# Four fused graph layers on one core: a pass's head is 16 groups instead of 24, and its last ring is unrolled

**Profile.** How to read it: one execution, slowest core, us unless ns; L and a number is a source line. 1 busy time by engine, 2 the same in 40 slices (tenths; PEclk the granted TensorE clock), 3 DMA queues, 4 the chain that set the end, 5 groups by cost and what they waited for, 6 DMA issues and landing times.

```text
span 3413.0 us, 70217 instructions
## 1 busy us (share of the span) xinstructions
PE 2457.0 (72%) x11640; PEld 1743.4 (51%) x11641; DVE 2094.2 (61%) x7308; ACT 1557.6 (46%) x4317; POOL 2298.0 (67%) x2379
## 2 busy tenths in 40 slices
PE   0888888898998997666666666665656666666565
PEld 0666666666666544444444444543444444444443
DVE  7766676767767524566666666664355555555556
ACT  1655655656655314666666666661122222222222
POOL 4677777777777203777777777774777777777770
PEclk9999999999999996677777777775576777777776
DMA  3455555555566782222222222221212122112111
GB/s 122 88 108 107 105 106 105 104 105 106 108 133 134 175 286 63 53 54 54 54 54 54 54 54 53 54 54 47 53 53 53 52 52 53 52 52 52 53 52 25
DMA packets 279216, 272.90 MB, mean 80 GB/s; under 512 B 203798, under 2 KB 220704, under 8 KB 278816
## 3 DMA queue, kind: packets, MB, share of 16 engines
q0 software_dynamic: 75264, 154.29, 20.8%
q1 hardware_dynamic: 203680, 116.24, 13.3%
HBM read 203.75 MB, written 66.61 MB: 79 GB/s over the span
## 4 chain that ended last, share of the span: by engine, by line
PE 35%; POOL 25%; issue 21%; DMA 8%; DVE 6%; ACT 2%; DVEq 1%; ACTq 1%; POOLq 0%; SPq 0%; PEldq 0%
POOL work L538 25%; PE bank L970 15%; PE bank L946 9%; DMA work<-node_table,stage 8%; PE bank L1147 4%; PE bank L1011 2%; PE bank L975 2%; PE bank L1007 1%; PE bank L953 1%; DVE agg L614 1%; PE bank L1074 1%; DVE agg L1414 1%; ACT stage L690 1%; DVE work L1327 0%; DVEq L654 0%
## 5 line engine op out<-in xcount | busy, mean ns | idle before, releaser
L538 POOL DMA_INDIRECT work<-node_table,stage x2352 | 2287.1, 972 | 1035.0 <-issue 835.5
L946 PE MATMUL bank<-work 128*128 128x140 f32 (+1 forms) x4704 | 1154.7, 365 | 754.7 <-DMA work<-node_table,stage 328.1
L946 PEld LDWEIGHTS bank<-work 128*128 128x128 f32 x4704 | 840.0, 236 | 1020.7 <-issue 462.9
L970 PE MATMUL bank<-agg 128*128 128x350 f32 (+1 forms) x2352 | 826.0, 464 | 0.0
L1329 DVE TENSOR_SCALAR work<-iota,key 128x140 f32<-128x140 f32 x1580 | 409.4, 300 | 351.2 <-issue 276.3
L665 ACT ACTIVATE agg<-iota,agg 128x128 f32<-128x128 f32 x1580 | 540.2, 390 | 170.0 <-issue 129.7
L683 ACT ACTIVATE agg<-bank 128x350 f32 x784 | 372.2, 475 | 523.1 <-PE bank L975 290.3
L1361 DVE TENSOR_TENSOR agg<-agg,bank 128x140 f32 (+1 forms) x1176 | 335.7, 285 | 401.0 <-PE bank L946 379.3
L970 PEld LDWEIGHTS bank<-agg 128*128 128x128 f32 (+1 forms) x2352 | 370.2, 171 | 118.9 <-issue 6.6
L675 ACT ACTIVATE agg<-agg,cols 128x256 f32<-128x256 f32 (+1 forms) x790 | 401.6, 508 | 29.5
L690 ACT ACTIVATE stage<-src 128x4 int32 (+1 forms) x588 | 115.4, 196 | 649.1 <-PE bank L946 647.6
(11 more groups left out here) (167 smaller groups left out, 1500.5 us busy)
## 6 DMA issues: line engine op xcount, KB each, us to landing
adjacency_weights<-agg SPq DMA_DIRECT2D x245, 240.0 KB
agg<-adjacency_weights SPq DMA_DIRECT2D x30, 1280.0 KB, 5.9
work<-node_table,stage POOLq DMA_INDIRECT x2352
agg<-in_logits SPq DMA_DIRECT2D x1, 3920.0 KB, 15.3
node_table<-work SPq DMA_DIRECT2D x48, 64.0 KB
out<-x SPq DMA_DIRECT2D x6, 256.0 KB
node_table<-hb SPq DMA_DIRECT2D x4, 320.0 KB
agg<-adjacency_weights SPq DMA_DIRECT2D x5, 132.5 KB, 2.5
```

What stands on the lines that cost most here:

```text
L538: return pool.indirect_dma_start(dst, None, table, bass.IndirectOffsetOnAxis(ap=index, axis=0))
L946: last = pe.matmul(ps[:, 0:n], msg[:, s, :], oh[:, s % (OHRING * GT), 0:n], start=(j == 0), stop=(j == GT - 1))
L970: last = pe.matmul(pa, lo, a, start=(j == 0), stop=(j == GT - 1 and carry is None))
```

**Starting point.**

| what | value |
|---|---|
| median of 3 runs | 3404.73 us (3398.09 to 3411.97) |
| profiled execution | 3414.79 us, its span 3413.0 us |
| mean granted TensorE clock | 0.817 |
| matmuls, busy | 2457.0 us, 72% |
| VectorE, busy | 2094.2 us, 61% |
| ScalarE, busy | 1557.6 us, 46% |
| GpSimd, busy | 2298.0 us, 67%, of it 2287.1 us in 2352 gathers (L538) |
| adjacency products of the last layer (L1074) | 504 matmuls, 160.6 us, mean 440 ns |

**Reference program.**

```python
edge_index = jnp.stack([src, dst])
h = jnp.maximum(_layernorm(x), 0.0)
x = x + _L0_gnn_ref(h, edge_weight, bases, w_comp, src, dst, edge_type_8)   # 8 relations
h = jnp.maximum(_layernorm(x), 0.0)
x = x + _L1_gnn_ref(h, edge_index, 3125, edge_weight, W, b, alpha)          # weighted mean
h = jnp.maximum(_layernorm(x), 0.0)
x = x + _L2_gnn_ref(h, node_vec, edge_weight, edge_attr_42, ...)            # two layers, 10 relations
h = jnp.maximum(_layernorm(x), 0.0)
x = x + _L3_gnn_ref(h, 3125, edge_index, W_rel, b_rel, W_root)              # mean, rows normalised
# a layer: msg = x[src] (* weight); agg = segment_sum(msg, (relation, dst));
#          (mean over a segment); out = sum over r of agg[r] @ W[r] (+ x @ root + bias)
```

**Change tried.** The head has 16 groups in place of 24, so body j now holds groups 16j+16 to 16j+31, and the last 8 groups are a ring of their own behind the loop, in which the first eight turns of block 23's finish run. The take of block b waits for group 16b+19 in place of 16b+23. In a body the take moves from turn 1 (turn 2 on ScalarE in pass 3) to 5, the fold from 3 to 7, the products from 5 to 9, the combine from 6 to 11, the deviation from 8 to 12, the affine step from 10 to 13, the ReLU of the nodes from 13 to 14, and the closing step from 14 to 15. Pass 3's closing code is put in another order.

```diff
+TAKE_AT = 5
 BODY = 16
-HEAD = 24
+HEAD = 16
+    BEHIND = LATE // STEP
@@ take
-            groups = min(BODY * b + HEAD, NG) if isinstance(b, int) else BODY * b + HEAD
+            groups = BODY * b + (BODY + BEHIND)
+            groups = min(groups, NG) if isinstance(b, int) else groups
@@ act_finish
-            if u == 2 and k in TAKEN_BY_ACT:
+            if u == TAKE_AT and k in TAKEN_BY_ACT:
                 take(act, k, b)
-            if u == 8 and k in NORMS:
+            if u == 12 and k in NORMS:
                 act_deviation(act, k, b)
-            if u == 13:
+            if u == 14:
                 act_nodes(act, k, b)
@@ act_pass02, behind the loop
-            for b in range(NB - 2, NB):
-                for u in range(BODY):
-                    act_finish(act, k, b, u)
+            ring_turns(NG - RING, 0, 16 * FLUSHES * (ITER - 2) if k == 0 else None, load(NG - RING, RING), NB - 2, 0)
+            for u in range(RING, BODY):
+                act_finish(act, k, NB - 2, u)
+            for u in range(BODY):
+                act_finish(act, k, NB - 1, u)
@@ act_pass3, behind the loop
-            for b in range(NB - 2, NB):
-                act_copy_nodes(act, k, b)
-                act_copy_transposed(act, k, b)
-                take(act, k, b)
-                act_root4(act, b - 1)
-                if b == NFULL:
-                    act.wait_ge(seg_done, RING + 3 * NG)
-                for c in range(NC):
-                    act_row(act, b, c)
-                    if c == 3:
-                        act_deviation(act, k, b)
-                        act_nodes(act, k, b)
+            b = NB - 2
+            body(b, RING)
+            act_copy_nodes(act, k, NFULL)
+            act_deviation(act, k, b)
+            act_nodes(act, k, b)
+            take(act, k, NFULL)
+            act_copy_transposed(act, k, NFULL)
+            act_root4(act, b)
+            for c in range(3, NC):
+                act_row(act, b, c)
+            act.wait_ge(seg_done, RING + 3 * NG)
+            for c in range(NC):
+                act_row(act, NFULL, c)
+            act_deviation(act, k, NFULL)
+            act_nodes(act, k, NFULL)
@@ pe_finish, and pe_gather_pass behind the loop
-            if u == 5:
+            if u == 9:
                 pe_products(pe, k, b)
+            ring_turns(NG - RING, ITER - 1, 0, NB - 2, 0)
@@ pe_last
-            for b in range(NB - 2, NB):
-                pe_turn_nodes(pe, 3, b)
-                pe_turn_root4(pe, b - 1, b)
-                pe_products(pe, 3, b)
-                pe_root4(pe, b - 1)
-                for c in range(NC):
-                    pe_part(pe, b - 1, c)
+            b = NB - 2
+            pe_products(pe, 3, b)
+            for c in range(RING // 2, NC):
+                pe_part(pe, b - 1, c)
+            pe_turn_nodes(pe, 3, NFULL)
+            pe_products(pe, 3, NFULL)
+            pe_turn_root4(pe, b, NFULL)
+            pe_root4(pe, b)
+            for c in range(NC):
+                pe_part(pe, b, c)
@@ dve_last
-            for b in range(NB - 2, NB):
-                dve_fold(dve, k, b)
-                dve_combine_fast(dve, k, b)
-                dve_root4(dve, b - 1)
-                for c in range(NC):
-                    if c == 3:
-                        dve_affine(dve, k, b)
-                    dve_part(dve, b - 1, c)
-                dve_split(dve, k, b)
-                dve.wait_ge(zeroed, b + (GATHER[k] * NB + 1))
-                close(dve)
+            b = NB - 2
+            dve_combine_fast(dve, k, b)
+            for c in range(RING // 2 - 1, NC):
+                dve_part(dve, b - 1, c)
+            dve_affine(dve, k, b)
+            dve_split(dve, k, b)
+            dve.wait_ge(zeroed, b + (GATHER[k] * NB + 1))
+            close(dve)
+            dve_fold(dve, k, NFULL)
+            dve_combine_fast(dve, k, NFULL)
+            dve_root4(dve, b)
+            for c in range(NC):
+                if c == 2:
+                    dve_affine(dve, k, NFULL)
+                if c == 4:
+                    dve_split(dve, k, NFULL)
+                dve_part(dve, b, c)
+            dve.wait_ge(zeroed, NFULL + (GATHER[k] * NB + 1))
+            close(dve)
@@ dve_gather_pass, finish and the loop
-                if u == 1 and k not in TAKEN_BY_ACT:
+                if u == TAKE_AT and k not in TAKEN_BY_ACT:
                     take(dve, k, b)
-                if u == 3:
+                if u == 7:
                     dve_fold(dve, k, b)
-                if u == 6:
+                if u == 11:
                     dve_combine_fast(dve, k, b)
-                if u == 10 and k in NORMS:
+                if u == 13 and k in NORMS:
                     dve_affine(dve, k, b)
-                if u == 14:
+                if u == 15:
                     dve.wait_ge(zeroed, b + (gi * NB + 1))
...
-                        if u == 9:
+                        if u == 7:
                             dve_root4(dve, b - 1)
...
+            turns(NG - RING, RING, NB - 2)
             for b in range(NB - 2, NB):
-                for u in range(BODY):
+                for u in range(RING if b == NB - 2 else 0, BODY):
                     finish(b, u)
```

More of the change, by code:

```diff
@@ L89, in graph_layers @@
     assert NB % BATCH == 0 and NREST > 0 and PAD_DST >= NC * CHUNK and NFULL == 4 * NFC
-    assert NG == HEAD + BODY * (NB - 2) and STEP * BODY == P
+    assert NG == HEAD + BODY * (NB - 2) + RING and STEP * BODY == P
+    BEHIND = LATE // STEP
+    assert BEHIND <= TAKE_AT - 1
     assert NB % PIECE == 0 and PAD_DST - N >= NB * WIN
@@ L426, in body @@
             def body(j):
+                sp_flush_ring(sp, 2 * j + 2, 0)
                 sp_flush_ring(sp, 2 * j + 3, 1)
-                sp_flush_ring(sp, 2 * j + 4, 0)
-            early = PIECES if EARLY_CHUNK else 1
+            early = PIECES if EARLY_CHUNK else 0
             with sp.Fori(0, NB - 2 - early) as j:
@@ L437, in sp_pass0 @@
                 body(j)
+            sp_flush_ring(sp, ITER - 1, 0)
         def sp_pass2(sp):
@@ L785, in act_pass02 @@
             with act.Fori(0, NB - 2) as j:
-                ring_turns(BODY * j + HEAD, 1, 32 * FLUSHES * j + 32 * FLUSHES if k == 0 else None,
+                ring_turns(BODY * j + HEAD, 0, 32 * FLUSHES * j + 16 * FLUSHES if k == 0 else None,
                            load(BODY * j + HEAD, RING), j, 0)
-                ring_turns(BODY * j + (HEAD + RING), 0, 32 * FLUSHES * j + 48 * FLUSHES if k == 0 else None,
+                ring_turns(BODY * j + (HEAD + RING), 1, 32 * FLUSHES * j + 32 * FLUSHES if k == 0 else None,
                            load(BODY * j + (HEAD + RING), RING), j, RING)
-            for b in range(NB - 2, NB):
-                for u in range(BODY):
-                    act_finish(act, k, b, u)
+            ring_turns(NG - RING, 0, 16 * FLUSHES * (ITER - 2) if k == 0 else None, load(NG - RING, RING), NB - 2, 0)
[3 more added lines that the diff above has]
+                act_finish(act, k, NB - 1, u)
         def act_pass3(act):
@@ L806, in stage_turn, with body @@
                     act_stage_pair(act, k, g + u, (u % RING) // PAIR)
-            def body(j):
-                for u in range(BODY):
+            def body(j, turns=BODY):
+                for u in range(turns):
                     act_finish(act, k, j, u)
-                    if u == 3 and not isinstance(j, int):
+                    if u == 3 and not (isinstance(j, int) and j == 0):
                         act_root4(act, j - 1)
@@ L1039, in ring_turns @@
                         pe_finish(pe, k, b, first_turn + u)
-                        if k == 3 and not isinstance(b, int):
+                        if k == 3 and not (isinstance(b, int) and b == 0):
                             pe_share(pe, b - 1, first_turn + u)
@@ L1047, in body @@
             def body(j):
-                ring_turns(BODY * j + HEAD, 2 * j + 3, 1, j, 0)
-                ring_turns(BODY * j + (HEAD + RING), 2 * j + 4, 0, j, RING)
+                ring_turns(BODY * j + HEAD, 2 * j + 2, 0, j, 0)
+                ring_turns(BODY * j + (HEAD + RING), 2 * j + 3, 1, j, RING)
             if k == 3:
@@ L1137, in chunk @@
                     late = last_chunk is None and PIECES > 2 and p < 2
-                    for u in range(BODY if late else 0):
+                    for u in range(RING if p == 0 else 0, BODY if late else 0):
                         pe_finish(pe, k - 1, NB - 2 + p, u)
@@ L1533, in turns @@
                     dve_add(dve, k, g + u, u % RING, places[u])
-                    if k == 3 and b is not None and not isinstance(b, int):
-                        if u == 9:
+                    if k == 3 and b is not None and not (isinstance(b, int) and b == 0):
+                        if u == 7:
                             dve_root4(dve, b - 1)
```

**Effect.** New time over old: 0.9849, so faster.

The changed kernel takes 3355.03 us (3353.99 to 3357.19, 4 runs) against 3407.77 us (3398.09 to 3411.97, 4 runs): a ratio of 0.9849 with a 95% interval of 0.9834 to 0.9864, 52.7 us less. The profiled execution took 3356.0 us, its span is 3354.2 us, the mean granted TensorE clock 0.796.

What follows compares the result with a forecast made beforehand. The prediction took gathers to set the pace in passes 2 and 3 and TensorE to fill pass 0. Savings at the pass ends, 2.7 + 2.3 + 3.4 + 3 + 0.5 = about 12 us, gave 3392 us, range 3378 to 3404.

Steps and rivals of the forecast that it cites:

- The step that failed: Loops of all passes: block steps move by one to five turns, amount unchanged, so the pace stays; no gain or loss counted.
- the sum: Savings at the ends of the passes: 2.7 + 2.3 + 3.4 + 3 + 0.5 = about 12 us, 0.35%.
- the gathers hide the steps in pass 2: Pass 2's loop: a gather every 1.277 us sets the pace and block work is mostly hidden.
- The ends of the passes: Blocks 23 and 24 finish there with no group to hide them; about 12 us to be saved.
- Pass 2's was forecast: End of pass 2: block 23's take and fold move into the last ring, saving 2.3 us before pass 3's gathers.
- Pass 3's was forecast: End of pass 3: savings of 3.4 us, 3 us and perhaps 0.5 us.
- the take and fold drawn into the last ring: End of pass 3: the stretch from the last group's matmuls to block 23's products goes, 3.4 us.
- three adjacency products of block 22: Three of seven move into the ring: 4.0 us at 440 ns a matmul, 3 counted because part would overlap the combine.
- the new order: New order of the last split, in pass 3's closing code: perhaps 0.5 us more saved.
- Pass 0's was forecast: End of pass 0: the stretch from block 23's take at 1150.53 to its products at 1153.26 goes, 2.7 us.
- The feared crowding of the late turns: Passes 0 and 2: 0.8 us stall for each of 46 blocks, 37 us, giving 3430 us; slower by over 0.5%: 0.06.
- The other possibility named for a larger gain: Pass 2: wider spacing removes some excess over 1.245 us a gather, at most 25 us; faster by over 0.5%: 0.33.

**Why the prediction was wrong.**

Right behind it, at turn 1, came the take of a block, 2.2 us of copies. VectorE fell behind by both together, TensorE, which fills pass 0 (359 us busy of 400), waited for its adds, and pass 0's gathers took 1096.2 us. Either remedy alone removes most of that: with the old kernel's VectorE code moved by 50 instructions and nothing else, the loads fell from 256 to 36 and the kernel took 3367.93 us against 3425.59; with only pass 0's steps moved to later turns, and all 256 loads left, it took 3377.48 us against 3422.75. The change did both at once, by the shorter head and by the later take, and 46.0 of its 58.8 us in the traces come from there.

**TensorE's clock took a share of it.** Behind TensorE's waits the granted clock of the kernel before fell to 1.2 GHz for 3.4 us or more, 17 times between pass 0's first jump and its last gather, where the five other kernels have 3 to 8 such stretches. From the first gather to the last its matmuls were busy for 944.8 us, and for 926.1 us in the old kernel with its code moved: 18.7 us of the 50.6 between the two are slower matmuls, 31.9 us are waits. The fall behind the waits is what the traces show; no run changed the clock alone.

**The step that failed** is the claim that the loops keep their pace because the steps of a block only move, which put pass 0's loop into the sum at nothing. It was read from the stretches of passes 2 and 3, where the gathers set the pace, and carried over to pass 0, of which it said only that TensorE fills it. That was true, and it is the reason why the order of VectorE's steps counts there: a wait of VectorE that passes 2 and 3 hide is paid in pass 0. The trace of before held the sign: at each of pass 0's 22 jumps VectorE stood idle for 4.4 to 5.2 us ahead of the first instruction of the body, with no releaser. Only the length of a single wait gives it away. In the stretch from 400 to 800 us the waits of that kind and line add up to 52.4 us before, the longest 4.8, and still to 47.7 us in the changed kernel, but there none is over 2.0 us.

**That the gathers hide the steps in pass 2** was right. The old kernel had 119 instruction loads in pass 2 as well, and the changed one 9; pass 2's gathers took 999.0 us before and 1001.0 after. With the old order of steps in pass 2 they took 1003.1 us where the loads were gone (the old kernel with its code moved by 50 instructions) and 1002.1 us where they stayed (the old kernel with pass 0's steps moved).

**The ends of the passes** were forecast at 12 us and gave 16.3. Pass 2's was forecast at 2.3 us and gave 2.7. Pass 3's was forecast at 6.9 us, from the take and fold drawn into the last ring (3.4), three adjacency products of block 22 (3) and the new order (0.5); it gave 7.9. From the end of the last group's matmuls to the products of block 24 it was 3361.06 - 3337.78 = 23.3 us before and is 3302.42 - 3286.67 = 15.8 us, so nearly all of it lies in finishing block 23. Pass 0's was forecast at 2.7 us, and the stretch from its last gather to pass 2's first is 5.7 us shorter. The 2.7 us were counted from the start of the take; TensorE had stood idle from the end of the last group's matmuls at 1149.17 to the products at 1153.26, which is 4.1 us, and all of that went. Another 1.7 us are the products of block 23 themselves, 3.58 us before, at a granted clock of 0.50, and 1.87 us now, at 1.00.

**The feared crowding of the late turns**, a stall of 0.8 us for each block in passes 0 and 2, did not show in pass 2, whose gathers took 2.0 us more. In pass 0 something of the kind may lie hidden: with the code kept in both, the old kernel's pass 0 took 1045.7 us and the changed one's 1050.2 and 1054.4, a loss of 4.5 to 8.7 us, or at most 0.4 us a block. Part of it may be that eight groups without a block became groups with one, in a pass where TensorE has no room; no run parts that from the new turns. So the change, without the accident of the code's place, is worth little: on one chip the old kernel with its code moved by 50 instructions took 3367.93 us and the changed one, moved by 128 and also without loads, 3362.20, which is 5.7 us or 0.17%. In these two traces the ends of the passes give 14.5 us and the gathers of the three passes take 8.3 us back.

**The other possibility named for a larger gain**, a better spacing in pass 2, named the right kind of effect in the wrong pass: pass 2's gathers gained nothing, and the new turns in pass 0 alone gave 45.3 us.

**What to carry to other kernels.**

Look at the instruction queue of the page before costing an edit that adds or removes unrolled code: 256 packets where 36 would do meant here that the code of two loops was loaded again in every body. Any edit ahead of such a loop moves it, so run the edit once more with filler that puts the loop back before its gain is put down to its idea. Where an engine has such a wait at its loop's jump, try its longest step several turns away from it: here two delays that were each nearly covered cost some 50 us when they touched.

**What the hardware showed.**

Whether the body of 283 instructions was loaded anew hung on where it began, and on nothing else that was tried: starting at VectorE's instruction 432 it cost 122 loads in pass 0 in three kernels, starting at 354 or 482 it cost 11 to 13. Pass 2's body of 295 instructions had 119 loads from 1082, 1084 and 1085, and 9 from 1006, 1132 and 1134. The rule behind it was not found. One that counts the blocks of 128 instructions that a body touches, four being too many, fits these nine places only if the blocks' borders are shifted by 54 to 66 instructions against the count of the trace; without that shift the bodies at 432 and 482 touch the same three blocks. The period was tried only once, by moving the body from 354 to 482. TensorE and ScalarE had no such wait behind their jumps: their median time from jump to next instruction stayed under 0.25 us.

The Trainium skill's page Runtime: NRT & Kernel Launch, section Instruction fetch mechanics, says that a taken branch whose target is not in the engine's current window of two pages forces a load and a stall, and puts that store at 32 KiB, or 512 instructions, for most engines, with a larger one for TensorE. The stall at the jump agrees, at 2.60 us; the blocks of the store are given as 16 KiB, and this trace's packets are of 8 KB (2.10 MB in 256).

What such a stall costs depends on the neighbour. VectorE's idle time of 4.3 to 5.4 us at the jump went with 50.5 us more in pass 0's gathers with a take of 2.2 us one group behind it (two traces from different chips; 57.7 us in the kernel's time on one chip), with 3.4 us in the kernel's time with plain groups between, and with nothing that can be seen in pass 2.

Part of that was TensorE's clock. In the kernel before it fell to 1.2 GHz behind 17 of pass 0's 22 jumps, 10 to 14 us after the jump, after TensorE had idled for 1.09, 1.03 and 1.70 us in the case looked at; with the code kept and the take where it was, it fell 3 times after the first jump.

The granted TensorE clock in passes 2 and 3 was lower in the changed kernel (0.70 in both stretches, against 0.77 and 0.74), and the pace of the gathers did not move. Its cause was not looked into.
